# A ring of four row-chunk slots instead of six, with the last five row pieces in two slots

**Profiler page.** The page is one execution under the profiler, slowest core; times in us unless marked ns, Lnnn a source line. Parts: engine busy times, 40 slices in busy tenths (PEclk is TensorE's granted clock), DMA queues, the critical chain, the costliest instruction groups (busy, mean ns, idle before and its releaser), DMA issues.

```text
span 842.5 us, 2989 instructions; the slowest of 8 cores (837.8 to 842.5 us)
## 1 busy us (share of the span) xinstructions
PE 360.3 (43%) x618; PEld 155.8 (18%) x618; DVE 336.5 (40%) x477; ACT 258.6 (31%) x296; POOL 321.5 (38%) x403
## 2 busy tenths in 40 slices
PE   0252252344324322524344354435343345788646
PEld 0110021111111110211111111112111112233435
DVE  3234235234244333444335333334443354443544
ACT  1323223322232232233223333323332234433422
POOL 6453553542634374475642244134233322120000
PEclk9966766566765867667866675666766666899978
DMA  8999999999999999999999999999999999999993
GB/s 276 337 338 340 341 342 338 336 340 337 335 340 336 340 336 326 342 341 341 336 338 340 341 338 333 338 338 338 336 337 338 339 340 331 334 336 332 332 330 128
DMA packets 39332, 278.34 MB, mean 330 GB/s; under 512 B 4369, under 2 KB 4754, under 8 KB 5778
## 3 DMA queue, kind: packets, MB, share of 16 engines
q1 hardware_dynamic: 39314, 278.15, 97.7%
HBM read 277.09 MB, written 1.05 MB: 330 GB/s over the span
## 4 chain that ended last, share of the span: by engine, by line
DMA 86%; ACT 5%; issue 4%; DVE 2%; POOL 2%; PE 1%; SPq 0%; DVEq 0%; POOLq 0%
DMA chunk<-adj_rows 86%; ACT chunk L335 5%; DVE parts L400 1%; PE banks L522 1%; POOL lane_sums L299 1%; POOL lane_sums L298 1%; PE banks L509 0%; DVE x_own L453 0%; POOL h_own L283 0%; SPq L225 0%; POOL root L323 0%; DVE newton_row L407 0%; POOL rstd L257 0%; DVE stats L387 0%; DVE scale L422 0%
## 5 line engine op out<-in xcount | busy, mean ns | idle before, releaser
L463 PE MATMUL banks<-t_tiles,dh 128*128 128x512 f32 x416 | 297.4, 881 | 451.0 <-ACT dh L367 451.0
L400 DVE TENSOR_REDUCE parts<-chunk 128x1 f32<-128x2048 f32 (+1 forms) x114 | 256.3, 2248 | 265.1 <-DMA chunk<-adj_rows 264.8
L335 ACT ACTIVATE chunk<-chunk 128x2048 f32<-128x2048 f32 (+1 forms) x113 | 213.8, 1892 | 445.2 <-DMA chunk<-adj_rows 445.2
L463 PEld LDWEIGHTS banks<-t_tiles,dh 128*128 128x128 f32 x416 | 115.2, 291 | 632.0 <-issue 632.0
L323 POOL TENSOR_TENSOR root<-total,minus_half 128x1 f32<-128x1 f32 x56 | 31.1, 556 | 326.6 <-DVE total L446 326.3
L446 DVE TENSOR_REDUCE total<-parts 128x1 f32<-128x5 f32 (+1 forms) x56 | 8.8, 158 | 155.7 <-ACT chunk L335 155.6
L298 POOL TENSOR_TENSOR lane_sums<-lane_sums,t_tiles 128x1024 f32<-128x1024 f32 x28 | 65.6, 2344 | 6.1 <-DMA t_tiles<-adj_cols 5.4
L299 POOL TENSOR_TENSOR lane_sums<-lane_sums,t_tiles 128x1024 f32<-128x1024 f32 x28 | 65.7, 2345 | 2.2
L283 POOL TENSOR_SCALAR x_ring<-x_ring,meanvar 128x256 f32<-128x256 f32 x56 | 63.8, 1149 | 2.9
L278 POOL TENSOR_SCALAR var_eps<-meanvar 128x2 f32<-128x2 f32 x32 | 7.3, 230 | 149.1 <-DVE meanvar L391 148.9
L367 ACT ACTIVATE dh<-x_ring,scale 128x256 f32<-128x256 f32 x52 | 26.4, 508 | 121.5 <-DVE scale L422 121.5
(11 more groups left out here) (47 smaller groups left out, 109.4 us busy)
## 6 DMA issues: line engine op xcount, KB each, us to landing
chunk<-adj_rows SPq DMA_DIRECT2D x222, 1024.0 KB, 19.7
t_tiles<-adj_cols SPq DMA_DIRECT2D x28, 1024.0 KB, 20.3
x_ring<-x_rows SPq DMA_DIRECT2D x7, 1024.0 KB, 22.7
t_own<-adj_cols SPq DMA_DIRECT2D x4, 1024.0 KB, 22.3
chunk<-adj_rows SPq DMA_DIRECT2D x3, 512.0 KB, 13.2
x_own<-x_rows SPq DMA_DIRECT2D x1, 1024.0 KB, 26.1
out_rows<-x_own SPq DMA_DIRECT2D x3, 256.0 KB, 2.6
chunk<-adj_rows SPq DMA_DIRECT2D x1, 384.0 KB, 8.6
```

The costliest lines, as they stand in the source:

```text
L335: nc.scalar.activation(rows, rows, ACT.Copy, accum_out=parts[:, tile, i:i + 1]).then_inc(act_summed, 1)
L400: nc.vector.tensor_reduce(parts[:, tile, i:i + 1], chunk[n % CHUNK_SLOTS][:, 0:WIDTHS[tile][i]], AX, ALU.add).then_inc(dve_summed, 1)
L463: last = nc.tensor.matmul(m_ps[:, IH * f + k, :], features[:, P * f:P * f + P], t_of(tile)[:, BANK * k:BANK * k + BANK], start=start, stop ...
```

**Old kernel.**

| what | before |
|---|---|
| time, median of 3 runs | 844.73 us (844.14 to 846.77) |
| the profiled execution: its time, its span | 844.71 us, 842.5 us |
| spans of the 8 cores | 837.8 to 842.5 us |
| busy: PE, DVE, ACT, POOL | 43%, 40%, 31%, 38% |
| DMA | 278.34 MB, mean 330 GB/s |
| chain that ended last | DMA 86%, ACT 5%, issue 4%, DVE 2%, POOL 2%, PE 1% |
| mean granted TensorE clock, core 2 | 0.714 |

**Computes.**

```python
h = jnp.maximum(_layernorm(x, axis=-1), 0.0)          # x: 8192 x 256, float32
adj_hat = adj + jnp.eye(adj.shape[0])                 # adj: 8192 x 8192, float32
d = 1.0 / jnp.sqrt(adj_hat.sum(axis=1))
norm_adj = d[:, None] * adj_hat * d[None, :]
return x + (norm_adj @ h) @ W.T + b                   # W: 256 x 256
```

**Modification.** The ring `chunk` has four slots of 1 MB instead of six. The last five pieces were 1024, 1024, 1024, 768 and 256 columns wide, each in a slot of its own; they are now 1024 and 1024 in one slot, and 1024, 640 and 384 side by side in the next, each with a semaphore of its own, and their loads wait for the slot's earlier chunk only.

```diff
 CHUNK = 2048
-WIDTHS = [[CHUNK] * (N // CHUNK)] * (FT - 1) + [[CHUNK] * (N // CHUNK - 2) + [CHUNK // 2] * 3
-                                               + [CHUNK * 3 // 8, CHUNK // 8]]
+LAST_PIECES = [(CHUNK // 2, CHUNK // 2), (CHUNK // 2, CHUNK * 5 // 16, CHUNK * 3 // 16)]
+WIDTHS = [[CHUNK] * (N // CHUNK)] * (FT - 1) + [[CHUNK] * (N // CHUNK - 2) + [w for s in LAST_PIECES for w in s]]
 CHUNKS = [(tile, sum(w[:i]), width) for tile, w in enumerate(WIDTHS) for i, width in enumerate(w)]
 FIRST_CHUNK = [sum(map(len, WIDTHS[:tile])) for tile in range(FT + 1)]
-CHUNK_SLOTS = 6
+CHUNK_SLOTS = 4
+PIECES_AT = FIRST_CHUNK[FT] - sum(map(len, LAST_PIECES))
+PIECE_PLACES = [(PIECES_AT + s, sum(widths[:i])) for s, widths in enumerate(LAST_PIECES) for i in range(len(widths))]
 PARTS = max(map(len, WIDTHS)) + 1
 PAD = 64
 
@@ -134,6 +136,7 @@
         out_ps = banks[:, :, 0:F]
 
         chunk_in = [sem(f"chunk_in{s}") for s in range(CHUNK_SLOTS)]
+        piece_in = [sem(f"piece_in{s}") for s in range(len(PIECE_PLACES))]
         t_in = [sem(f"t_in{s}") for s in range(T_SLOTS)]
         own_in = [sem(f"own_in{s}") for s in range(OWN_PAIRS)]
         x_in = [sem(f"x_in{s}") for s in range(X_SLOTS)]
@@ -186,6 +189,17 @@
 
             return t_own[:, tile - FT, :] if tile >= FT else t_tiles[tile // 2 % T_SLOTS][:, tile % 2, :]
 
+        def chunk_of(n):
+
+            at, first = PIECE_PLACES[n - PIECES_AT] if n >= PIECES_AT else (n, 0)
+            return chunk[at % CHUNK_SLOTS][:, first:first + CHUNKS[n][2]]
+
+        def landed(n):
+
+            if n >= PIECES_AT:
+                return piece_in[n - PIECES_AT], 16
+            return chunk_in[n % CHUNK_SLOTS], 16 * (n // CHUNK_SLOTS + 1)
+
         block = ctx.enter_context(nc.Block())
 
         @block.sync
@@ -220,11 +234,10 @@
             for n, (tile, first, width) in enumerate(CHUNKS):
                 if n >= CHUNK_SLOTS:
 
-                    before = n - CHUNK_SLOTS
+                    before = (PIECE_PLACES[n - PIECES_AT][0] if n >= PIECES_AT else n) - CHUNK_SLOTS
                     sp.wait_ge(act_summed if before % 2 else dve_summed, before // 2 + 1)
-                sp.dma_start(chunk[n % CHUNK_SLOTS][:, 0:width],
-                             adj_rows[tile, first // CHUNK, :, first % CHUNK:first % CHUNK + width]).then_inc(
-                                 chunk_in[n % CHUNK_SLOTS], 16)
+                sp.dma_start(chunk_of(n), adj_rows[tile, first // CHUNK, :, first % CHUNK:first % CHUNK + width]
+                             ).then_inc(landed(n)[0], 16)
 
                 if n != FIRST_CHUNK[tile] + 3:
                     continue
@@ -330,8 +343,8 @@
                     n = FIRST_CHUNK[tile] + i
                     if n % 2 == 0:
                         continue
-                    act.wait_ge(chunk_in[n % CHUNK_SLOTS], 16 * (n // CHUNK_SLOTS + 1))
-                    rows = chunk[n % CHUNK_SLOTS][:, 0:WIDTHS[tile][i]]
+                    act.wait_ge(*landed(n))
+                    rows = chunk_of(n)
                     nc.scalar.activation(rows, rows, ACT.Copy,
                                          accum_out=parts[:, tile, i:i + 1]).then_inc(act_summed, 1)
 
@@ -396,9 +409,8 @@
                     n = FIRST_CHUNK[tile] + i
                     if n % 2:
                         continue
-                    dve.wait_ge(chunk_in[n % CHUNK_SLOTS], 16 * (n // CHUNK_SLOTS + 1))
-                    nc.vector.tensor_reduce(parts[:, tile, i:i + 1], chunk[n % CHUNK_SLOTS][:, 0:WIDTHS[tile][i]],
-                                            AX, ALU.add).then_inc(dve_summed, 1)
+                    dve.wait_ge(*landed(n))
+                    nc.vector.tensor_reduce(parts[:, tile, i:i + 1], chunk_of(n), AX, ALU.add).then_inc(dve_summed, 1)
 
             def scale_of(tile):
```

**Predicted.** The prediction took DMA transfers to bound the stage that the change touches. It added 2.0 us for stalls and 0.1 us for the wider last piece to 844.7 us, giving 846.8 us, range 841.5 to 857.

**Outcome.** Change in run time: +0.45%.

| | before | after |
|---|---|---|
| time, median on the same chip | 845.17 us (842.99 to 846.77, 13 runs) | 848.64 us (845.93 to 854.24, 13 runs) |
| ratio to before | | 1.0045, 95% interval 1.0029 to 1.0060 |
| the profiled execution: its time, its span | 844.71 us, 842.5 us (core 2) | 846.60 us, 844.4 us (core 7) |
| spans of the 8 cores in it | 837.8 to 842.5 us | 837.3 to 844.4 us |
| median landing of a 1 MB chunk after its issue | 19.7 us | 12.6 us |

The change costs 3.5 us on the medians. The times of after also scatter twice as far as those of before.

What follows compares the result with a forecast made beforehand.

Steps and rivals of the forecast that it cites:

- Transfers bound the kernel: From 12 to 820 us the DMA engines are 99 to 100% busy at 329 to 339 GB/s; DMA carries 86% of waits.
- A shorter ring costs time only where the DMA engines run dry: In the transfer-bound stage bytes stay the same, so a shorter ring loses only at dry spots and gains nothing while engines are busy.
- the queue of 9.3 us covers the usual refill: With four slots a freed slot leaves three chunks queued, about 9.3 us, against one sum of 2.1 to 2.3 us.
- its way to a longer time: Engines lagging by turns, unevenness that six slots hid: at 1% of the stream some 8 us; slower had chance 0.40.
- Four or five stalls of 0.5 us each, 2 us: Steps with two column pairs: GpSimd's four additions delay the root, slots are held 8 to 9 us; 2 us lost in all.
- A last piece 0.14 us dearer: At the end, the last piece is 384 columns wide instead of 256, about 0.14 us more on VectorE.
- At the end the slowest engine sets the time, and a shorter ring does not help: At 826 to 830 us most DMA engines have no more work; the slowest sets the end, with no help from the ring.
- The way to a faster kernel: Fast engines' lead bounded, bandwidth left to the slow one: 2 to 4 us of ragged end vanish, about 841.5 us; faster 0.18.

**Why the prediction was right in the sum and wrong in its main step.**

The prediction said 846.8 us, 2.1 us over before, with a range of 841.5 to 857; the kernel measured 848.64 us, 3.5 us over before. The direction held and the size came out low. That the total came so near is luck in part: nearly all of the forecast loss was put on long stalls, and most of the measured loss is there without them.

**Main cause.** The ring of four slots itself costs most of the time: on one chip, 2.6 of the 3.6 us lost are there without the long stalls and the dry stretch that they caused. In a few steps GpSimd makes four additions before the root that VectorE waits for, and these long stalls hold the slots. With four slots and two of the additions put behind the root, so that the long stalls and the one stretch in which the DMA engines ran dry were gone, the kernel still took 1.0031 of the time before on each of two chips ([1.0018, 1.0044] and [1.0017, 1.0045]), beside 1.0043 [1.0026, 1.0061] for the changed kernel on the second of them. With six slots the same reordering measured 1.0001 [0.9992, 1.0010], and the new cut of the last pieces 0.9991 [0.9980, 1.0002]. With three slots and the reordering it was 1.0318 [1.0289, 1.0347].

**Transfers bound the kernel: right.** From 30 to 800 us the DMA engines stayed over 99% busy outside one stretch (mean of the cores). With three slots 100 loads in mid-stream took 316.6 us, with five 309.8 us, 2.2% less, and the kernel took about 3% longer.

**"A shorter ring costs time only where the DMA engines run dry", the queue of 9.3 us covers the usual refill: this step failed.** With no dry stretch at all, four slots still cost 2.6 us (mean over the runs of the slowest core's span, 848.3 against 845.7 us). The step treated the 16 DMA engines as one queue. They drift: the 16 increments that one load gives its semaphore, one for each DMA engine, came 8.7 us apart late in the kernel before, and 3.6 us apart in the changed one. A slot comes free only when all 16 have come and the sum is done, so an engine with a lead has that much less queued: of the 9.3 us a lead of some 3.7 us takes a good part. With four slots this did not slow the engine furthest behind: the 251st load had its last increment at 787.5 us in the mean core, before and after, and only the engines ahead of it were held back. In the profiled executions the time went at the end, as told below. The prediction had a cost of the ring outside the stalls as its way to a longer time, as unevenness that six slots hid, and priced it at 8 us; it was 2.6 us, and it should have stood in the sum.

**Four or five stalls of 0.5 us each, 2 us: mechanism seen once, count and share wrong.** There were three waits of VectorE over 5 us, and the DMA engines ran dry in one, near 375 us. In the other two, 6 MB of loads were queued instead of 5 MB. The rate fell to 288 and 284 GB/s for 10 us each, which on that core is about 3 us of bytes; but with the stalls taken away the kernel gained only about 1 us on the same chip, which is not clear of noise. A likely reason, argued from the drift: it was the engines with a lead that ran dry first. The drift fell from 3.7 to 2.2 us there, a lead that would not have ended the kernel sooner.

**A last piece 0.14 us dearer: too small to be seen,** as six slots with the new pieces, 0.9991 [0.9980, 1.0002], show.

**At the end the slowest engine sets the time, and a shorter ring does not help: right in its sign, and a cost put at nothing.** Before, most DMA engines had stopped by 826 us and the last went on to about 832 us. After, they stayed over 90% busy until 832 us and stopped nearly together. The way to a faster kernel that the prediction named was that a bounded lead leaves bandwidth to the slow engine, for 2 to 4 us. The lead was bounded, from 8.7 to 3.6 us, but the slow engine gained nothing by it. On the contrary, from the last increment of the 251st load to that of the last one it took 42.2 to 42.6 us in the profiled executions with six or five slots, and 43.8 to 44.3 us in all five with four. Engines that run ahead have fewer bytes left for the end (12.5 to 12.7 MB in all were to come with six slots, 13.7 to 14.0 MB with four); that this is the reason is argued.

**Not in the prediction: the slowest core.** Over all runs on one chip, the mean core lost 1.6 to 1.8 us, and the slowest core of each run 2.6 (no long stalls) to 3.6 us (the changed kernel). The cores scatter more with a shorter ring: the standard deviation of the cores' spans within a run was 1.5 us with six slots, 2.2 us with four without long stalls, 2.8 us in the changed kernel, and 5.0 us with three (on another chip).

**What stays open.** That the shorter ring costs time is shown by the run times. With four slots the profiled executions, one for each run, show 1.2 to 2 us of it in the last 17 loads (251st to last); why the cores scatter more, which is the rest, was not tried. With three slots the DMA engines' share fell by 1% and the rate by 2.1% against five slots; the rest came as longer packets, 390 against 383 ns. In the dry stretch of the changed kernel too the share fell to 0.93 and 0.95, while the rate was 15 to 16% under that of before. Why packets take longer there was not tried. The loss also differs between chips: the changed kernel measured 1.0045 and 1.0043 on two of them and 1.0013 [0.9997, 1.0029] on a third, on which the kernel before was faster too (839.3 us); there its mean core lost nothing (835.1 against 835.2 us), though the end of its profiled execution was as slow as that of the other four-slot kernels.

**What to carry to other kernels.**

A ring's depth is better reckoned per DMA engine than for their sum: take from the queued time the spread between the first and the last increment of one load's semaphore, the time of the consumer and its longest stall, and see what is left. No run here tests this as a formula. Without the long stalls, four slots cost 0.3% on two chips; on a third, five slots were as good as six and three cost 3.2%. Before putting a loss down to a dip in the rate, take the dip away: the dip looked like 3 us and was worth about 1. And before putting a loss down to a lower mean rate, see where in the stream the engine furthest behind has lost anything: here, with four slots, it was at the end.

**What the runs showed that was not expected.**

- The DMA engines' drift grows through the whole kernel where the ring allows it: with six slots from 2.9 us in the first 200 us to 8.7 us after 630 us, at a rate that hardly moved (338, 338, 338 and 337 GB/s in the windows 30 to 290, to 410, to 700 and to 800 us, mean of the cores). With five, four and three slots it was 6.2, 3.7 and 1.5 us late in the kernel.
- A DMA share of 0.99 to 1.00 does not say that the rate is at its best. With four slots and the long stalls gone the share was 0.999 between 410 and 700 us, and the mean of the cores 334.9 GB/s, against 336.5 and 337.0 GB/s with six slots on the same chip: packets of 8 KB took 389.0 ns in the mean against 386.5 ns.
